# Turning the router's logits on VectorE, out of PSUM, instead of on ScalarE and TensorE

## Chip, cores and metric

One Trainium2 chip (trn2), one core. The metric is device time in microseconds of the whole program, one launch that holds both layers. Lower is better.

## What is computed

The input is x with 128 sequences of 32 tokens and 512 features, 4096 tokens in all, in fp32. Layer 0 adds to x a linear layer and a mixture of low-rank adapters: each token's two best experts of eight are chosen by a router. Layer 1 adds a gated MLP (512 to 1376 to 512) with an adapter of rank 16 for each sequence. Cut to layer 0, which the change touches:

```python
base = einsum('btd,od->bto', x, W)
logits = einsum('btd,ed->bte', x, Wr)               # 8 experts
logits = logits + one_hot(language_ids, 8) * 5.0
topw, topi = top_k(logits, 2)
weights = softmax(topw)
gates = sum(one_hot(topi, 8) * weights[..., None], axis=-2)
h = einsum('btd,erd->bter', x, A)                   # 8 x 16 ranks
x = x + base + 2.0 * einsum('bter,bte,eor->bto', h, gates, B)
```

Layer 1 is `x + down(silu(gate(x)) * up(x))` with its low-rank terms.

## The kernel before

Layer 0 runs over 8 chunks (`NCH`) of 512 tokens (`N`), layer 1 over 32 tiles of 128 tokens. Every fp32 operand is split into a high and a low part in fp32r (ScalarE's copy makes the high part, VectorE's subtraction at L710 the low one, helper `lo`), and a product is three matmuls, high by high (L1091), high by low (L1092) and low by high (L1093). All of it is written out by hand, engine by engine; each engine runs its own instructions in program order, and semaphores order them across engines. No planner decides anything.

In one chunk of layer 0 TensorE does this:

- `router(c)` (L1105, L1106): 8 matmuls that sum the logits into `rot[:, 1, :]`. The 8 experts stand there in the partitions, twice (for the high and low parts of the router's weights, together 16 rows), and the tokens along the free dimension.
- four products of three matmuls for h, into `rot[:, 0, :]`. In front of the third, TensorE waits for `logitT_copied`; behind it, it turns the logits: four transposes of 16 by 128 (L1122), which write `aux` with the tokens in the partitions, and raise `logit_turned`.
- 16 products for the base, four to each bank of `acc`. In front of the last bank (m = 3) it waits for `gates_done` and turns the gates into `rot[:, 2, :]` (L1133); behind them it raises `base_summed`.
- four products of the gated h (`hg`) with B, behind a wait for `hg_lo_done`; then `router(c + 1)`.

ScalarE copies `rot[0:16, 1, :]` into `logitT` (L503 for chunk 0, L594 for the others) for TensorE to turn. In a chunk it also copies h (`h_sb`, L564), takes the exponential `ex` (L566), makes the high parts of up to four pieces of layer 1's weights (`split_hi`), of `hg` (L580) and of the next chunk's x (`x_hi`, L587), copies the result out (`y_out`, L591), and issues the load of x for a later chunk (L512), behind the copy L594.

VectorE's order in a chunk is: a part of the plan that groups layer 1's sequences by adapter (`PLAN`, chunks 1, 2, 3 and 5; 16 to 32 short instructions, each waiting for the one before), the gates from L909 to L942 (14 instructions, most of them waiting for the one before), the low parts of the weights' pieces (`split_lo`), the product of h and gates (`hg_sb`, L948), its low part `hg_lo`, and the four low parts `x_lo` of the next chunk's x. The two additions at L909 and L912 read the turned logits in `aux`.

The adapters' pieces are split in two buffers, `parts`, and SyncE stores them to DRAM from there (L280, L285, L288). ScalarE waits for the store of a buffer's last piece before it overwrites the buffer (`parts_stored`). Two of these stores carry the piece `bdn` to `bd_scratch` in chunk 3, and ScalarE waits for them in chunk 4 (L535). VectorE's work on that piece, and then `hg_sb`, stand behind this.

```python
BEFORE, BEHIND = (0,) * 8, (2, 4, 4, 4, 4, 4, 3, 0)      # pieces of weights split in each chunk
PLAN = {1: plan_counts, 2: plan_first, 3: plan_bins, 5: plan_batches}
```

## Time and profile before

| | |
|---|---|
| median of 3 runs | 986.99 us (986.78 to 991.52) |
| the profiled execution's own time | 991.3 us |
| its span | 989.8 us |
| granted clock, mean over the span | 0.999 |
| TensorE matmul busy | 974.5 us, 98% |
| VectorE busy | 416.6 us, 42% |
| ScalarE busy | 217.6 us, 22% |
| GpSimd busy | 236.4 us, 24% |

The profiled execution lies with the slowest of the three runs. Layer 0 takes the first 170 us of its span, about 19.4 us for a chunk. Shares over the whole span say little about layer 0; read its chunks one by one. In the timeline a row has its start, its duration, the engine and line, and in brackets how long the engine was idle before it and what ended that. Matmuls overlap: the distance from one start to the next is what one costs.

### The profile page before, as it was taken

How to read it: one execution, taken by the hardware profiler on the slowest of the kernel's cores; microseconds unless marked ns; L12 is line 12 of the kernel's file. 1: busy time of each engine (PE TensorE's matmuls, PEld its weight loads, DVE VectorE, ACT ScalarE, POOL GpSimd, SP SyncE). 2: the span in 40 equal slices, each digit the busy share in tenths (PEclk: the TensorE clock that was granted, in tenths of full speed). 3: DMA queues.
4: the chain of work that ended last, by engine and by line, in shares of the span. 5: the costliest groups of instructions: out<-in, count | busy, mean ns of one | idle time of the engine just before them, and what ended most of it. 6: DMA issues, size and time to landing. Idle time of an engine off the chain costs nothing.

```text
span 989.8 us, 18337 instructions
## 1 busy us (share of the span) xinstructions
PE 974.5 (98%) x5476; PEld 873.1 (88%) x5476; DVE 416.6 (42%) x958; ACT 217.6 (22%) x331; POOL 236.4 (24%) x455
## 2 busy tenths in 40 slices
PE   7999999999999999999999999999999999999997
PEld 5878788899999999999999999999999999999997
DVE  5786654443333333333333333333333333333332
ACT  4544444221111111111111111111111111111111
POOL 2001101232222222222222222222222222223112
PEclk9999999999999999999999999999999999999999
DMA  7789977877666666776666666767666666666643
GB/s 281 277 278 212 328 269 230 227 190 198 187 186 192 193 190 192 193 193 193 190 177 191 184 189 185 191 182 193 188 188 191 179 185 182 188 182 195 174 142 99
DMA packets 156979, 197.58 MB, mean 200 GB/s; under 512 B 88403, under 2 KB 117844, under 8 KB 155540
## 3 DMA queue, kind: packets, MB, share of 16 engines
q1 hardware_dynamic: 110304, 99.36, 37.7%
q10 hardware_dynamic: 29092, 53.05, 17.4%
q0 software_dynamic: 17552, 44.79, 14.2%
q8 instruction: 15, 0.25, 0.1%
q14 instruction: 16, 0.13, 0.1%
HBM read 137.48 MB, written 59.64 MB: 199 GB/s over the span
## 4 chain that ended last, share of the span: by engine, by line
PE 94%; DMA 3%; DVE 2%; issue 0%; ACT 0%; SPq 0%; DVEq 0%; ACTq 0%
PE acc L1188 26%; PE rot L1091 9%; PE rot L1092 9%; PE rot L1093 9%; PE acc L1091 7%; PE acc L1092 7%; PE acc L1093 7%; PE aux L1091 4%; PE aux L1092 4%; PE aux L1093 4%; DMA bd_scratch<-parts 2%; PE rot L1165 2%; PE aux L1165 1%; PE acc L1165 1%; PE rot L1173 1%; DMA a_sb<-a 1%
## 5 line engine op out<-in xcount | busy, mean ns | idle before, releaser
L1188 PE MATMUL acc<-wd,z_hi 128*128 128x272 f32 x1364 | 227.7, 288 | 0.0
L1188 PEld LDWEIGHTS acc<-wd,z_hi 128*128 128x128 f32 x1364 | 195.0, 188 | 0.8
L1091 PE MATMUL rot<-wg,xs_hi 128*128 128x480 f32 (+3 forms) x384 | 145.1, 378 | 0.0
L1092 PE MATMUL rot<-wg,xs_hi 128*128 128x480 f32 (+3 forms) x384 | 144.0, 375 | 0.0
L1093 PE MATMUL rot<-wg,xs_lo 128*128 128x480 f32 (+3 forms) x384 | 143.8, 374 | 0.0
L1188 PE MATMUL acc<-wd,z_lo 128*128 128x272 f32 x682 | 140.8, 287 | 0.0
L482 POOL DMA_DIRECT2D out<-res x124 | 62.2, 502 | 202.2 <-DVE res L1020 189.6
L1188 PEld LDWEIGHTS acc<-wd,z_lo 128*128 128x128 f32 x682 | 106.4, 188 | 0.0
L450 POOL DMA_DIRECT2D xt_in<-x_scratch x128 | 69.0, 539 | 155.0 <-issue 155.0
L458 POOL DMA_DIRECT2D res<-xt_scratch x124 | 68.7, 555 | 74.1 <-DMA out<-res 69.0
L543 ACT CAST xs_hi<-xt_in 128x512 fp32r<-128x512 f32 x32 | 19.8, 620 | 299.2 <-issue 292.1
L710 DVE TENSOR_TENSOR xs_lo<-xt_in,xs_hi 128x512 fp32r<-128x512 f32 x32 | 22.1, 692 | 146.9 <-ACT xs_hi L543 146.9
L1093 PEld LDWEIGHTS rot<-wg,xs_lo 128*128 128x128 f32 x384 | 72.1, 188 | 10.2
L1092 PEld LDWEIGHTS rot<-wg,xs_hi 128*128 128x128 f32 x384 | 72.1, 188 | 9.5
L1091 PEld LDWEIGHTS rot<-wg,xs_hi 128*128 128x128 f32 x384 | 72.2, 188 | 8.8
L1091 PE MATMUL aux<-wg,xs_hi 128*128 128x512 f32 (+2 forms) x192 | 74.1, 386 | 0.8 <-issue 0.8
L1000 DVE TENSOR_TENSOR s_sb<-s_sb,rot 128x384 f32<-128x384 f32 (+2 forms) x48 | 30.3, 630 | 105.8 <-PE rot L1165 82.9
L644 ACT CAST z_hi<-z 128x1408 fp32r<-128x1408 f32 x31 | 42.5, 1372 | 137.7 <-DMA z<-act_scratch 137.7
L1092 PE MATMUL aux<-wg,xs_hi 128*128 128x512 f32 (+2 forms) x192 | 72.7, 379 | 0.0
L1093 PE MATMUL aux<-wg,xs_lo 128*128 128x512 f32 (+2 forms) x192 | 72.6, 378 | 0.0
L1092 PE MATMUL acc<-wg,xs_hi 128*128 128x512 f32 (+2 forms) x192 | 71.3, 371 | 0.0
L1093 PE MATMUL acc<-wg,xs_lo 128*128 128x512 f32 (+2 forms) x192 | 71.1, 370 | 0.0
(235 smaller groups left out, 1452.8 us busy)
## 6 DMA issues: line engine op xcount, KB each, us to landing
act_scratch<-y ACTq DMA_DIRECT2D x31, 704.0 KB, 4.2
z<-act_scratch ACTq DMA_DIRECT2D x124, 176.0 KB, 4.4
b_sb<-b_scratch SPq DMA_DIRECT2D x128, 128.0 KB, 2.6
b_sb<-b_scratch SPq DMA_DIRECT2D x128, 120.0 KB, 2.4
b_sb<-b_scratch SPq DMA_DIRECT2D x128, 96.0 KB, 2.4
adn_sb<-adn_scratch SPq DMA_DIRECT2D x64, 176.0 KB, 4.8
x_scratch<-y_out SPq DMA_DIRECT2D x8, 1024.0 KB, 5.2
xt_in<-x_scratch POOLq DMA_DIRECT2D x128, 64.0 KB, 2.3
```

The source lines that it names most:

```text
L450: pool.dma_start(xt_in[:, q].rearrange("p k t -> p (k t)"), x1_dram[bass.ds(b // PCH, 1), :, bass.ds(b % PCH * (KD * SEQ), KD * SEQ)].rear ...
L458: pool.dma_start(to[SEQ * j:SEQ * j + SEQ], turned[j]).then_inc(done, 16)
L482: pool.dma_start(out_v[bass.ds(b, 1)].rearrange("n t d -> (n t) d"), res[SEQ * q:SEQ * q + SEQ].rearrange("p g c -> p (g c)")).then_inc(ou ...
L543: nc.scalar.copy(xs[s][0][:].rearrange("p k (b t) -> p b k t", b=BPT), xt_in[:]).then_inc(xs_hi_done, 1)
L644: nc.scalar.copy(z_hi[:].rearrange("p f (g b) -> p g f b", g=BPT), z[:]).then_inc(z_hi_done, 1)
L710: nc.vector.tensor_tensor(out, x, hi.bitcast(F32), ALU.subtract).then_inc(done, 1)
L1000: nc.vector.tensor_tensor(h1, h1, up_ps[par][:, 0:FN[fb]], ALU.mult).then_inc(h1_done, 1)
L1091: nc.tensor.matmul(out, wh, xh, start=first, stop=False, skip_group_check=True)
L1092: nc.tensor.matmul(out, wh, xl, start=False, stop=False, skip_group_check=True)
L1093: return nc.tensor.matmul(out, wl, xh, start=False, stop=last, skip_group_check=True)
L1165: nc.tensor.matmul((gate_ps, up_ps)[g][(s + fb) % 2][:, first:first + FN[fb]], st[:, g], b_sb[:, at:at + FN[fb]], start=False, stop=True, ...
L1188: mm = nc.tensor.matmul(down_ps[h], part[:, f], wd[:, w, h * DH:(h + 1) * DH], start=(f == 0 and part is z_hi and w == 0), stop=False, ski ...
```

## The change

ScalarE's copy of the logits and TensorE's four transposes go, in all 8 chunks, and with them the semaphore `logitT_copied` and the tile `logitT`. VectorE waits for `logitT_summed` and transposes the logits itself, reading PSUM: four instructions, each on 32 partitions by 128 elements (four blocks of 32 by 32). Number q takes tokens 32q to 32q+31 of every 128 and writes them to partitions 32q to 32q+31 of `logit_t`. VectorE then waits for all four, and the two additions read `logit_t` in SBUF. TensorE waits for the four transposes in front of `router(c + 1)`, which overwrites the bank they read. ScalarE's load of x (L512) no longer stands behind the copy.

```diff
--- before.py
+++ after.py
@@ -138,7 +138,7 @@
         h_sb = sb("h_sb", [P, N], where=only0)
         hg_sb = sb("hg_sb", [P, N], where=only0)
         hg_hi, hg_lo = pair("hg", [P, N], only0)
-        logitT = sb("logitT", [2 * E0, N], where=only0)
+        logit_t = sb("logit_t", [P, SUB, SEQ], where=only0)
         lower = sb("lower", [P, E0, E0], where=only0)
         lang_sb = sb("lang_sb", [P, NCH * SUB], I32, only0)
         expert_no = sb("expert_no", [P, E0], I32, only0)
@@ -212,7 +212,7 @@
         x_landed = [sem("x_landed0"), sem("x_landed1")]
         x_hi_done, x_lo_done = sem("x_hi_done"), sem("x_lo_done")
         h_summed, h_copied = sem("h_summed"), sem("h_copied")
-        logitT_summed, logitT_copied, logit_turned = sem("logitT_summed"), sem("logitT_copied"), sem("logit_turned")
+        logitT_summed, logit_turned = sem("logitT_summed"), sem("logit_turned")
         gate_step, shifted, ex_done = sem("gate_step"), sem("shifted"), sem("ex_done")
         gates_done, gates_turned = sem("gates_done"), sem("gates_turned")
         hg_done, hg_hi_done, hg_lo_done = sem("hg_done"), sem("hg_hi_done"), sem("hg_lo_done")
@@ -499,8 +499,6 @@
                     nc.scalar.copy(wr_both[:, :, 0:E0], wr_sb[:]).then_inc(w0_hi_done, 1)
             act.wait_ge(a0_landed, 16)
             nc.scalar.copy(a0_hi[:], a0_sb[:]).then_inc(w0_hi_done, 1)
-            act.wait_ge(logitT_summed, 1)
-            nc.scalar.copy(logitT[:], rot[0:2 * E0, 1, :]).then_inc(logitT_copied, 1)
             for m in range(KD):
                 act.wait_ge(w0_eye, m + 1)
                 cols = slice(m * P, (m + 1) * P)
@@ -589,12 +587,9 @@
                 for m in range(KD):
                     act.wait_ge(l0_summed, KD * c + m + 1)
                     nc.scalar.copy(y_out[:, :, m], acc[:, m].rearrange("p (b t) -> p b t", b=PCH)).then_inc(x1_ready, 1)
-                if c < NCH - 1:
-                    act.wait_ge(logitT_summed, c + 2)
-                    nc.scalar.copy(logitT[:], rot[0:2 * E0, 1, :]).then_inc(logitT_copied, 1)
-                    if c + 3 < NCH:
-                        act.wait_ge(x_lo_done, KD * (c + 2))
-                        load_x(c + 3)
+                if c + 3 < NCH:
+                    act.wait_ge(x_lo_done, KD * (c + 2))
+                    load_x(c + 3)
             def silu(i, s, fb):
 
                 n, par = NB * i + fb, (s + fb) % 2
@@ -903,9 +898,14 @@
                 if c in PLAN:
                     PLAN[c]()
                 dve.wait_ge(gate_step, g0)
-                dve.wait_ge(logit_turned, c + 1)
-
-                shares = aux[:, 0:SUB * 2 * E0].rearrange("p (s two e) -> p s two e", s=SUB, two=2)
+                dve.wait_ge(logitT_summed, c + 1)
+
+                for q in range(P // SEQ):
+                    nc.vector.transpose(logit_t[SEQ * q:SEQ * q + SEQ],
+                                        rot[0:SEQ, 1, :].rearrange("p (s q t) -> p s q t", s=SUB, q=P // SEQ)[:, :, q]).then_inc(logit_turned, 1)
+                dve.wait_ge(logit_turned, P // SEQ * (c + 1))
+
+                shares = logit_t[:, :, 0:2 * E0].rearrange("p s (two e) -> p s two e", two=2)
                 nc.vector.tensor_tensor(logit[:], shares[:, :, 1], bias[:, c * SUB:(c + 1) * SUB, :],
                                         ALU.add).then_inc(gate_step, 1)
                 dve.wait_ge(gate_step, g0 + 1)
@@ -1112,16 +1112,7 @@
                 if c == 0:
                     pe.wait_ge(w0_lo_done, 2)
                 for k in range(KD):
-                    if k == 2:
-                        if c == 0:
-                            pe.wait_ge(consts_done, 3)
-                        pe.wait_ge(logitT_copied, c + 1)
                     mm = product(rot[:, 0, :], both((a0_hi, a0_lo), k), both(X, k), k == 0, k == KD - 1)
-                    if k == 2:
-                        for s in range(SUB):
-                            turned = nc.tensor.transpose(aux[:, 2 * E0 * s:2 * E0 * (s + 1)], logitT[:, s * P:(s + 1) * P],
-                                                         ident[0:2 * E0, 0:2 * E0])
-                        turned.then_inc(logit_turned, 1)
                 mm.then_inc(h_summed, 1)
                 for m in range(KD):
                     if c == 0:
@@ -1142,6 +1133,7 @@
                     product(acc[:, m], both((b0_hi, b0_lo), slice(m * P, (m + 1) * P)), both((hg_hi, hg_lo)),
                             False, True).then_inc(l0_summed, 1)
                 if c < NCH - 1:
+                    pe.wait_ge(logit_turned, P // SEQ * (c + 1))
                     router(c + 1)
 
             pe.wait_ge(split_lo_done, N_WGU)
```

The two places where the order changes, with the semaphores that each row waits for. The first is VectorE in chunk 1, behind the last steps of `plan_counts`. Before:

```order
L806 TENSOR_SCALAR col<-index 32x1 [waits plan_step]
L807 SCALAR_TENSOR_TENSOR col<-col 32x1 [waits plan_step]
L909 TENSOR_TENSOR logit<-aux,bias 128x32 [waits logit_turned,gate_step,plan_step]
L912 TENSOR_TENSOR logit<-logit,aux 128x32 [waits gate_step]
L914 TENSOR_REDUCE top<-logit 128x4 [waits gate_step]
```

And with the change:

```order
L801 TENSOR_SCALAR col<-index 32x1 [waits plan_step]
L802 SCALAR_TENSOR_TENSOR col<-col 32x1 [waits plan_step]
L904 STREAM_TRANSPOSE logit_t<-rot 32x128 [waits logitT_summed,gate_step,plan_step]
L904 STREAM_TRANSPOSE logit_t<-rot 32x128 x3
L909 TENSOR_TENSOR logit<-logit_t,bias 128x32 [waits logit_turned]
L912 TENSOR_TENSOR logit<-logit,logit_t 128x32 [waits gate_step]
```

Four transposes stand in front of the gates; three of the four have no wait of their own. The second place is TensorE in a chunk's products for h (here chunk 0). Before:

```order
L1091 MATMUL rot<-x_hi,a_hi 128x512 [waits logitT_copied,consts_done]
L1092 MATMUL rot<-x_lo,a_hi 128x512
L1093 MATMUL rot<-x_hi,a_lo 128x512
L1122 MATMUL aux<-ident,logitT 128x16 x4
L1091 MATMUL rot<-x_hi,a_hi 128x512
L1092 MATMUL rot<-x_lo,a_hi 128x512
L1093 MATMUL rot<-x_hi,a_lo 128x512
L1091 MATMUL acc<-x_hi,w_hi 128x512 [waits w0_lo_done]
```

And with the change:

```order
L1091 MATMUL rot<-x_hi,a_hi 128x512
L1092 MATMUL rot<-x_lo,a_hi 128x512
L1093 MATMUL rot<-x_hi,a_lo 128x512
L1091 MATMUL acc<-x_hi,w_hi 128x512 [waits w0_lo_done]
```

The transposes and the wait for ScalarE's copy are gone, and the matmuls of h run on without a break.

## Rows read from the trace of the kernel before

**Rows 1.** The page: busy us by engine, share of the span, instructions.

```profile
PE 974.5 (98%) x5476; PEld 873.1 (88%) x5476; DVE 416.6 (42%) x958; ACT 217.6 (22%) x331; POOL 236.4 (24%) x455
```

**Rows 2.** TensorE's waits over the span: in total us, times, longest.

```profile
PE acc L1091 <- DVE hg_lo L710: 2.3, 2, 2.0
```

**Rows 3.** Timeline, TensorE, chunk 1: start us, us, what [idle before].

```profile
33.17 0.39 PE L1092 MATMUL rot<-x_lo,a_hi 128*128 128x512 f32 x1
33.40 0.39 PE L1093 MATMUL rot<-x_hi,a_lo 128*128 128x512 f32 x1
...
34.07 0.50 PE L1091 MATMUL rot<-x_hi,a_hi 128*128 128x512 f32 x1
...
34.64 0.40 PE L1093 MATMUL rot<-x_hi,a_lo 128*128 128x512 f32 x1
```

**Rows 4.** Waits, first 180 us: VectorE for the turned logits, us, times, longest.

```profile
DVE logit L909 <- PE aux L1122: 12.1, 4, 3.9
```

**Rows 5.** VectorE's transposes by shape: us in total, mean ns, idle before.

```profile
L1009 DVE STREAM_TRANSPOSE y<-s_sb 128x384 f32<-128x384 f32 x63 | 36.4, 578 | 3.4
...
L1013 DVE STREAM_TRANSPOSE y<-s_sb 128x96 f32<-128x96 f32 x31 | 7.3, 234 | 0.0
```

**Rows 6.** Timeline, VectorE: four short calls without a wait; two that wait.

```profile
11.46 0.90 DVE L725 TENSOR_TENSOR w_sb<-w_sb,ident 128x128 f32<-128x128 f32 x4 [1.27 <-DMA w_sb<-w]
...
55.59 0.23 DVE L849 STREAM_TRANSPOSE ids_row<-col 32x64 f32<-32x64 f32 x1
55.86 0.23 DVE L850 STREAM_TRANSPOSE ids_row<-col 32x64 f32<-32x64 f32 x1
```

**Rows 7.** Timeline, VectorE and TensorE, end of chunk 1.

```profile
43.70 0.69 DVE L948 TENSOR_TENSOR hg_sb<-h_sb,rot 128x512 f32<-128x512 f32 x1 [1.21 <-PE rot L1133]
45.07 0.69 DVE L710 TENSOR_TENSOR hg_lo<-hg_sb,hg_hi 128x512 fp32r<-128x512 f32 x1 [0.69 <-ACT hg_hi L580]
...
46.28 0.40 PE L1091 MATMUL acc<-hg_hi,b_hi 128*128 128x512 f32 x1
```

**Rows 8.** Timeline, VectorE and TensorE, end of chunk 2.

```profile
64.05 0.68 DVE L948 TENSOR_TENSOR hg_sb<-h_sb,rot 128x512 f32<-128x512 f32 x1
...
66.16 0.50 PE L1091 MATMUL acc<-hg_hi,b_hi 128*128 128x512 f32 x1 [0.33 <-DVE hg_lo L710]
```

**Rows 9.** Timeline, ScalarE, turn of chunk 2 to chunk 3.

```profile
64.76 0.62 ACT L580 CAST hg_hi<-hg_sb 128x512 fp32r<-128x512 f32 x1 [3.59 <-DVE hg_sb L948]
65.92 2.19 ACT L587 CAST x_hi<-x_in 128x512 fp32r<-128x512 f32 x4 [0.54 <-PE acc L1093]
...
71.11 0.38 ACTq L512 DMA_DIRECT2D x_in<-xT  x1
```

**Rows 10.** Timeline, VectorE, chunk 3.

```profile
83.05 0.69 DVE L948 TENSOR_TENSOR hg_sb<-h_sb,rot 128x512 f32<-128x512 f32 x1 [1.00 <-PE rot L1133]
```

**Rows 11.** Timeline, SyncE's DMA issues, and the tile bd_scratch.

```profile
80.95 1.37 SPq L285 DMA_DIRECT2D bd_scratch<-parts  x2
...
DMA to landing us min/median/max: 1.8/2.1/20.3
```

**Rows 12.** Windows: us, busy by engine, PEclk, DMA share, GB/s.

```profile
84.00:90.00 6.00, 6.00 (x27) 4.87 (x26) 3.19 (x5) 4.51 (x9) 0.00 (x0) 1.00 0.86 39
90.00:102.00 12.00, 12.00 (x56) 9.60 (x56) 5.78 (x16) 3.08 (x6) 1.08 (x2) 1.00 1.01 394
```

**Rows 13.** Timelines, ScalarE and TensorE, end of chunk 4.

```profile
102.04 1.05 ACT L535 CAST parts<-stage 128x1024 fp32r<-128x1024 f32 x1 [5.59 <-DMA bd_scratch<-parts]
...
107.17 0.50 PE L1091 MATMUL acc<-hg_hi,b_hi 128*128 128x512 f32 x1 [1.99 <-DVE hg_lo L710]
```

**Rows 14.** Timeline, VectorE, chunk 5.

```profile
124.11 0.69 DVE L948 TENSOR_TENSOR hg_sb<-h_sb,rot 128x512 f32<-128x512 f32 x1 [1.14 <-PE rot L1133]
```

**Rows 15.** Windows as in rows 12: TensorE's first 9 us, and the next.

```profile
5.45:14.38 8.93, 8.29 (x17) 5.04 (x18) 5.61 (x12) 5.49 (x10) 2.27 (x4) 1.00 0.72 232
14.38:23.31 8.93, 8.93 (x43) 7.46 (x43) 7.75 (x20) 2.84 (x5) 1.06 (x2) 1.00 1.01 380
```

## The prediction

> **What bounds the kernel now.** I read the page first: TensorE is busy 98% of the span [rows 1], so what counts is its own time and the places where it waits. Its waits come next. In layer 0 it waits twice for `hg_lo`, 2.3 us together and 2.0 of it at one place [rows 2]. Everything the change touches lies in the first 170 us; layer 1, over 800 us, keeps every instruction and should only move in time. So the account runs chunk by chunk and follows three things: when TensorE gets to the products of `hg`, when VectorE has `hg_lo` ready, and when a store lands on which VectorE hangs. It is made against the profiled execution, 991.3 us.
>
> **What TensorE gives up.** Two matmuls of h start 0.23 us apart (33.17 to 33.40). Without the transposes the third start behind 33.40 would come 0.69 later; it comes at 34.64, 1.24 later [rows 3]. So the four transposes and the uneven start behind them cost 0.55 us a chunk. Over 8 chunks that is 4.4 us, or 0.45%, the most that the removal can give. ScalarE's copies give nothing of their own: ScalarE stands waiting for other engines in the same stretch [rows 9].
>
> **What VectorE takes on.** The trace has no transpose of 32 by 128. The nearest by size take 0.234 us at 96 elements and 0.578 at 384 [rows 5]; the line between them gives 0.27 at 128. Short calls without a wait between them start 0.225 us apart (four in 0.90). Transposes that each wait for the last one start 0.27 apart and last 0.23 [rows 6], so a wait adds 0.04. If the four overlap as the first kind do, they take 3 x 0.19 + 0.27 + 0.04, about 0.9 us; one after the other 4 x 0.31, about 1.25. I take 1.0 us a chunk, nearer the first, since three of the four have no wait, and keep both for the range. Were reading PSUM or 32 partitions far worse, the 384-element row bounds it: 4 x 0.58, or 2.3 us.
>
> A rule of the Trainium skill speaks for the upper end (VectorE: DVE Perf Modes, Two Vector instructions with no wait between them): an instruction whose output starts in another group of 32 partitions than the last one's is held until all earlier ones have finished, and here each of the four writes another group. By it the price would be 1.25 and the forecast below 0.5 us higher. The short calls of [rows 6] all write the same partitions, so they don't test it.
>
> **Chunks 0 and 1.** VectorE had 1.21 us to spare ahead of `hg_sb` in chunk 1. It starts chunk 1 0.55 earlier (chunk 0's transposes are gone) and works 1.0 longer, so it is 0.45 late, while TensorE brings the gates 1.10 earlier: 1.21 - 0.45 - 1.10 is -0.34. Behind it `hg_lo` ends at 45.76 and is used at 46.28 [rows 7], and these 0.52 us cover it. TensorE is 1.10 us ahead and loses nothing.
>
> **Chunk 2.** Here the cover is gone: VectorE has no idle time ahead of `hg_sb`, and TensorE already waits 0.33 us at 66.16 [rows 8], because the plan's short instructions fill VectorE. Its x comes 1.10 earlier and it works 1.0 longer, so the products of `hg` start at 66.06, only 0.10 earlier. TensorE would have been there 3 x 0.55 earlier and now waits 0.33 + 1.65 - 0.10, about 1.9 us. Nearly the whole saving of three chunks is gone.
>
> **Chunk 3.** `hg_hi` ended at 65.38, but `x_hi` had to wait for TensorE until 65.92 [rows 9]. Now `hg_hi` ends at 65.28 and `x_hi` follows at once, 0.64 earlier. VectorE, full again, is 0.64 early and works 1.0 longer, so 0.36 late. Its idle time ahead of `hg_sb` was 1.00 us [rows 10]; 0.36 goes to the delay and 0.65 to TensorE, which comes 0.10 + 0.55 sooner. That is just used up, and TensorE keeps its 0.65.
>
> **Chunk 4.** The stores to `bd_scratch` are issued at 80.95, behind VectorE's splits, and land 20.3 us later [rows 11]. Meanwhile the DMA engines move 39 GB/s for 6 us and then run full at 394 [rows 12]. ScalarE waits 5.59 us for that landing, VectorE for ScalarE, and TensorE stands 1.99 us until 107.17 [rows 13]. The stores now leave 0.36 late. I let them land as much later, since the row nearest to the question is the store's own: the `hg` product starts at 107.53, 0.4 us later than before. Were the landing fixed by the backlog, it would be 107.17; were the hold gone, 105.18 - 0.10 - 1.10, or 103.98. The gates of chunk 4 now start some 2 us earlier (VectorE waited up to 3.9 us for the turned logits [rows 4]), which brings nothing, as the store is what ends last.
>
> **Chunks 5 to 7.** Three times 0.55 is gained on a start that is 0.36 late: 1.3 us ahead. In chunk 5 the plan's data, and the 1.0 us of transposes behind them, make VectorE some 1.1 late (a wait for the turned logits of 0.3 goes), and TensorE comes 0.19 early; together that just exceeds VectorE's 1.14 us ahead of `hg_sb` [rows 14], and the cover behind `hg_sb`, as in chunk 1, takes the rest. In chunks 6 and 7 the former wait of 3.9 us covers the transposes. The new wait ahead of `router(c + 1)` costs nothing: the transposes end over 10 us before it.
>
> **The sum.** Layer 0 ends 1.3 us sooner and layer 1 moves with it: 990.0 against the profiled 991.3. The median of the three runs, 987.0, lies 4.3 below that execution, with the two faster ones, and gives 985.7. That is 0.13%, while 0.5% is about what a measurement of this kernel can tell from no change.
>
> **Rivals.**
>
> *More is left, because the store does not hold chunk 4.* For it: the 39 GB/s look like an accident of one moment, and runs at 987 may not have it. Then only chunk 2 is lost and five chunks gain 0.55: 0.10 + 2.75, 984.1. If those runs had the hold and it goes, 1.99 more: 982.1.
>
> *All of TensorE's time is gained.* That needs VectorE to keep up in chunk 2, against its zero idle time: 982.6.
>
> *Slower, by TensorE's clock.* The place is chunk 4. TensorE gets there 1.20 earlier and leaves 0.36 later, so it stands 3.55 us instead of 1.99. Behind 1.99 us the matmuls came back at full rate. At the start of the program, out of a standstill of 5.45 us, 17 matmuls fall into 8.93 us (with one wait of 0.6) and 39, beside the transposes, into the next 8.93 [rows 15]: some 0.43 us apart and 0.23, the rates of 1.2 and of 2.4 GHz (the column of the clock does not show it there). If 3.55 us is enough for the clock to fall, the same 9 us cost 9 x (1 - 0.23/0.43) = 4.2 us: 989.9. The Trainium skill (TensorE: Matmul & The Clock Gate, Why this matters for your kernels) warns of idle gaps between bursts of matmuls for this reason. Against it: the rows hold no stall in mid-kernel after which the matmuls slowed down.
>
> *Slower, by the load of x.* L512 is issued when ScalarE's copy is through (71.11 in chunk 2 [rows 9]). Without the copy it leaves 1 to 2 us sooner, and in chunk 3 it then shares the DMA engines with the `bd_scratch` stores. If its 1 MB and the 1 MB of the x1 store went first, at 394 GB/s they would put the landing off by up to 5 us: 990.7.
>
> *The transposes cost 2.3 us each chunk.* Then chunk 2 loses 1.3 us more, and the store and chunk 5 as well: about 989.
>
> **Chances.** Forecast 0.42; no hold by the store 0.25; full gain 0.05; clock 0.15; load of x 0.07; costly transposes 0.06. The range, 982.3 to 990.3, runs from just under the full gain to just over the clock case; it leaves out the hold that vanishes and the load of x. Faster by over 0.5% (below 982.1) needs the former and a little more: 0.06. Slower by over 0.5% (above 991.9) needs two of the slow cases at once: 0.05. The rest, 0.89, lies within.
>
> **What would show it.** Right: no L1122 rows and an even 0.23 us through the products of h; four transposes in about 1.0 us; a wait of TensorE of 1.6 to 2.2 us ahead of the `hg` product in chunk 2, of over 3 us in chunk 4, and none in the other chunks; VectorE's 12.1 us of waits [rows 4] shrunk. Wrong: a wait of TensorE in chunks 3 or 5 (the transposes cost more), no wait in chunk 4 (the store is no hold), matmuls 0.43 apart behind a wait (clock), or another length of layer 1.

## The result and the profile after

The changed kernel takes 993.09 us (median of 9 runs, 988.19 to 996.11), the kernel before 988.20 in the same comparison (9 runs, 986.78 to 991.52). The ratio is 1.0049, with a 95% interval of 1.0028 to 1.0069: about half a per cent slower, and outside the range of the prediction. The profiled execution took 995.52 us, 2.4 above the median of its nine; its span is 994.0, 4.2 more than before, at a mean granted clock of 0.993.

The page of the changed kernel, busy time and the row of the granted clock:

```profile
PE 970.7 (98%) x5444; PEld 871.1 (88%) x5444; DVE 426.1 (43%) x990; ACT 213.3 (21%) x323; POOL 236.4 (24%) x455
...
PEclk9999799999999999999999999999999999999999
```

TensorE is busy 3.8 us less than in [rows 1] and VectorE 9.5 more. The 7 is the fifth slice of 24.9 us, 99 to 124 us, where the granted clock fell; in the others it did not. TensorE's waits over the span (us in total, times, longest) show the same place:

```profile
PE acc L1091 <- DVE hg_lo L705: 11.2, 3, 8.0
```

In [rows 2] that was 2.3 us, twice. TensorE's timeline has the three, in chunks 0, 2 and 4, each ahead of the products of `hg` with B. I call the first of these matmuls the third product, as it stands behind the products for h and for the base:

```profile
25.93 0.47 PE L1091 MATMUL acc<-hg_hi,b_hi 128*128 128x512 f32 x1 [0.87 <-DVE hg_lo L705]
...
66.02 0.50 PE L1091 MATMUL acc<-hg_hi,b_hi 128*128 128x512 f32 x1 [2.29 <-DVE hg_lo L705]
...
111.85 0.79 PE L1091 MATMUL acc<-hg_hi,b_hi 128*128 128x512 f32 x1 [7.99 <-DVE hg_lo L705]
112.44 0.63 PE L1092 MATMUL acc<-hg_lo,b_hi 128*128 128x512 f32 x1
...
115.85 0.59 PE L1091 MATMUL acc<-hg_hi,b_hi 128*128 128x512 f32 x1
116.28 0.39 PE L1092 MATMUL acc<-hg_lo,b_hi 128*128 128x512 f32 x1
...
173.11 0.37 PE L1091 MATMUL rot<-wg,xs_hi 128*128 128x448 f32 x1
```

The two executions differ from the start on. In the kernel before the matmuls for chunk 0's h start 0.43 us apart up to 13.82, in the changed one 0.23 apart from 10.60 on. By their spacing these are the two levels of the clock, 1.2 and 2.4 GHz, though the column of the granted clock shows 1.00 in both. Chunk 0's first base matmul starts at 15.52 before and at 13.14 with the change; of these 2.38 us the transposes make some 0.55, by [rows 3]:

```profile
15.52 0.39 PE L1091 MATMUL acc<-x_hi,w_hi 128*128 128x512 f32 x1
13.14 0.49 PE L1091 MATMUL acc<-x_hi,w_hi 128*128 128x512 f32 x1
```

The rest is not the change's doing. Five of the kernels profiled below have the kernel before's chunks 0 to 2. In three of them this matmul starts at 13.87 to 14.08, and chunk 2's third product at 64.53 to 64.75; in the other two it is 16.07 and 16.17, and 66.71 and 66.82. The changed kernel's chunk 2 hardly follows its start: 66.02 to 66.42 behind an early one (five profiles), 66.47 and 66.55 behind a late one. So at 66.02 TensorE is 0.14 us ahead of [rows 8], but some 1.3 us or more behind what the kernel before does with a start as early. `hybrid5`, which leaves chunks 0 to 4 as before, has it here:

```profile
64.53 0.50 PE L1102 MATMUL acc<-hg_hi,b_hi 128*128 128x512 f32 x1 [0.32 <-DVE hg_lo L713]
```

Between these two executions the loss is in chunk 4. The third product starts at 111.85, 4.68 us later than in [rows 13]. The next ten starts take 4.43 us, up to 116.28; before, the same ten took 2.43, from 107.17 to 109.60. These are the 2.00 us of the clock. The rows of the kernel before:

```profile
109.60 0.39 PE L1092 MATMUL acc<-hg_lo,b_hi 128*128 128x512 f32 x1
...
168.25 0.37 PE L1091 MATMUL rot<-wg,xs_hi 128*128 128x448 f32 x1
```

From then on the change gives back: layer 1's first matmul is at 173.11, against 168.25 before, so of 6.68 us 1.82 were regained in the rest of chunk 4 and chunks 5 to 7, 0.6 a chunk. Layer 1 starts 4.86 late and the span ends 4.2 late; in layer 1 the kernel before had one wait of 0.76 us without a visible releaser that this one has not.

Why the third product is late stands in ScalarE's timeline, in the rows of the tile `bd_scratch` and in SyncE's DMA issues:

```profile
106.71 1.04 ACT L533 CAST parts<-stage 128x1024 fp32r<-128x1024 f32 x1 [9.79 <-DMA bd_scratch<-parts]
...
DMA to landing us min/median/max: 1.8/2.1/24.3
...
81.62 1.38 SPq L285 DMA_DIRECT2D bd_scratch<-parts  x2
```

The stores left 0.67 us later than in [rows 11] and took 24.3 us to land in place of 20.3. ScalarE, which waits for them ahead of its next piece, started 4.67 late. That makes up the 4.68. The windows of 6 us show what the DMA engines did meanwhile (columns: window, busy us of each engine, granted clock, DMA share, GB/s):

```profile
78.00:84.00 6.00, 6.00 (x30) 4.93 (x30) 5.26 (x8) 2.40 (x3) 2.14 (x4) 1.00 1.10 83
84.00:90.00 6.00, 6.00 (x27) 4.83 (x26) 3.38 (x6) 4.12 (x8) 0.00 (x0) 1.00 0.84 31
90.00:96.00 6.00, 6.00 (x28) 4.94 (x27) 5.53 (x19) 1.68 (x4) 0.00 (x0) 1.00 0.74 242
96.00:102.00 6.00, 6.00 (x30) 4.99 (x29) 1.39 (x2) 0.92 (x1) 1.08 (x2) 1.00 1.04 414
```

As in [rows 12], the queues are occupied but almost nothing moves; the recovery comes in the third window. Into the recovery two loads of weights are issued by GpSimd, at 96.46 and 98.47:

```profile
96.46 0.54 POOL L430 DMA_DIRECT2D stage<-bgu  x1 [12.90 <-DVE parts L705]
98.47 0.53 POOL L430 DMA_DIRECT2D stage<-wgu  x1 [1.47 <-DVE wg L705]
```

Before they were issued at 98.27 and 99.41. They wait for pieces 14 and 15 to be split on VectorE, and those come earlier because chunk 4's gates do. From 92 to 104 us the loads' queue moved 2.54 MB and the stores' 1.15; in the kernel before, 1.74 and 2.19. The next store of an adapter's piece, to `b_scratch`, leaves sooner too, at 96.19 and not 98.00.

What VectorE pays stands in its timeline in chunk 4 and in the rows of the tile `logit_t`:

```profile
89.81 1.32 DVE L904 STREAM_TRANSPOSE logit_t<-rot 32x128 f32<-32x128 f32 x4 [1.51 <-PE rot L1106]
91.17 0.19 DVE L909 TENSOR_TENSOR logit<-logit_t,bias 128x32 f32<-128x32 f32 x1
```

```profile
L904 DVE STREAM_TRANSPOSE logit_t<-rot x32: 298/306/311, 16.1 to 157.5; 32x128 f32<-32x128 f32 x32
...
  PE rot L1106: 8.0, 4
```

One transpose takes 0.306 us and four take 1.32 up to the last one's end, 1.36 up to the next instruction: one after the other, without overlap. The wait of [rows 4] has shrunk from 12.1 to 8.0 us.

### The profile page after: what moved, and what is told of

It reads as the page before. It is cut to its first block, busy times and chain, and to the rows that moved or that the text cites. A ratio compares the mean times of both kernels' runs of the same rounds, so it can differ in the third digit from the quotient of the medians.

```text
span 994.0 us, 18303 instructions
## 1 busy us (share of the span) xinstructions
PE 970.7 (98%) x5444; PEld 871.1 (88%) x5444; DVE 426.1 (43%) x990; ACT 213.3 (21%) x323; POOL 236.4 (24%) x455
## 4 chain that ended last, share of the span: by engine, by line
PE 90%; DVE 5%; DMA 3%; issue 1%; ACT 0%; SPq 0%; DVEq 0%; ACTq 0%
PE acc L1180 26%; PE rot L1092 9%; PE rot L1091 9%; PE rot L1093 9%; PE acc L1091 6%; PE acc L1092 6%; PE acc L1093 6%; PE aux L1091 4%; PE aux L1092 4%; PE aux L1093 4%; DMA bd_scratch<-parts 2%; PE rot L1157 2%; PE aux L1157 1%; PE acc L1157 1%; DMA w_sb<-w 1%; PE rot L1165 1%
## 5 line engine op out<-in xcount | busy, mean ns | idle before, releaser
L1000 DVE TENSOR_TENSOR s_sb<-s_sb,acc 128x512 f32<-128x512 f32 (+2 forms) x48 | 30.3, 632 | 97.5 <-PE acc L1157 79.2
```

The lines of the kernel that those rows point to most:

```text
L1000: nc.vector.tensor_tensor(h1, h1, up_ps[par][:, 0:FN[fb]], ALU.mult).then_inc(h1_done, 1)
```

## The experiments

Each ratio is to the kernel before, measured beside it on the same chip, with its 95% interval. The median of before was 988.2 to 989.6 us in these comparisons.

### Each half of the change alone

`b_dve` is the kernel before with four transposes on VectorE whose results nobody uses (and one memset at the start, which the cut leaves out):

```diff
+                for q in range(4):
+                    nc.vector.transpose(tied[SEQ * q:SEQ * q + SEQ]...[:, 0:P],
+                                        above[0:SEQ]...[:, 0:P]).then_inc(spared_done, 1)
                 dve.wait_ge(logit_turned, c + 1)
```

> The kernel before, TensorE's transposes and ScalarE's copy kept, with four transposes of 32 by 128 added on VectorE ahead of its wait for the turned logits (SBUF to SBUF, each to another group of 32 partitions; their output isn't used). It is the price of VectorE's part alone. Theory B (1.35 us on VectorE where it is full is the loss): TensorE's wait in chunk 2 goes from 0.33 to about 1.7, the stores leave later, and it is 4 us or more slower than before, as much as the change with its own saving added back. Theory A (the early gates and the loads that follow them make most of it): 1.5 to 3 us slower, since in chunk 4 VectorE's wait for the turned logits hides the four.

Measured: 1.0079 (1.0062 to 1.0096). That is theory B's side: 4 us or more by VectorE's part alone. `a_no_turn` is the changed kernel without them: the transposes and the waits on them are left out, and the gates come from zero logits and the bias.

```diff
-                for q in range(P // SEQ):
-                    nc.vector.transpose(logit_t[SEQ * q:SEQ * q + SEQ], ...).then_inc(logit_turned, 1)
-                dve.wait_ge(logit_turned, P // SEQ * (c + 1))
+                dve.wait_ge(logit_turned, 1)
...
-                    pe.wait_ge(logit_turned, P // SEQ * (c + 1))
```

> The changed kernel without VectorE's four transposes: logit_t is filled with zeros once, so all gates are the bias's alone. It is TensorE's saving alone, with the gates as early as in the changed kernel. By the forecast's sum, 4.4 us less TensorE work and nothing added: 0.9955 of before, if chunk 4's store does not hold longer. If theory A is right and the early gates bring the loads forward, TensorE waits 3 us or more in chunk 4 all the same, and it is 1 to 2 us faster than before at most.

Measured: 1.0001 (0.9979 to 1.0022), 984.97 to 995.70 us over 12 runs. So VectorE's part costs 7.8 us alone, TensorE's brings nothing that can be measured alone, and together they cost 4.9. TensorE's timelines of `b_dve` and then of `a_no_turn`:

```profile
67.44 0.50 PE L1096 MATMUL acc<-hg_hi,b_hi 128*128 128x512 f32 x1 [1.66 <-DVE hg_lo L711]
112.08 0.80 PE L1096 MATMUL acc<-hg_hi,b_hi 128*128 128x512 f32 x1 [5.62 <-DVE hg_lo L711]
```

```profile
63.86 0.50 PE L1089 MATMUL acc<-hg_hi,b_hi 128*128 128x512 f32 x1 [0.93 <-DVE hg_lo L705]
104.86 0.50 PE L1089 MATMUL acc<-hg_hi,b_hi 128*128 128x512 f32 x1 [3.14 <-DVE hg_lo L705]
```

With VectorE unburdened, chunk 4 still has a wait, of 3.14 us: TensorE comes earlier and the stores do not land earlier by as much (20.5 us behind their issue). Both profiled executions began early (13.39 and 14.10 for chunk 0's first base matmul), so the kernel to set beside them is `hybrid5`, with 64.53 in chunk 2 and 104.78 in chunk 4. Against that `b_dve` is 2.9 us late in chunk 2, and `a_no_turn` 0.7 early there and level in chunk 4, where the hold has taken all that TensorE had saved. The profiled execution of `a_no_turn` took 987.6 us; its other runs reach 995.7, so this bound is wide.

### What one transpose costs

`a_one_group` is the changed kernel with all four transposes written to the first 32 partitions, two to each of two tiles, and zero logits in place of the turned ones.

```diff
-                    nc.vector.transpose(logit_t[SEQ * q:SEQ * q + SEQ],
+                    nc.vector.transpose((above, tied)[q // 2][0:SEQ]...[:, P * (q % 2):P * (q % 2) + P]...,
```

> The changed kernel, with all four transposes written to the first 32 partitions (of the tiles above and tied), and logit_t filled with zeros once: same instructions, same sizes, but no change of the group of 32 partitions from one to the next. If a change of group makes each wait for the last (0.345 us from one to the next in the changed kernel's profile), the four now start 0.25 us or less apart and take 1.1 us or less together. If a transpose of 32 by 128 out of PSUM simply takes 0.34 us, they take 1.3 us as before.

One run: 992.89 us. VectorE's timeline:

```profile
90.37 0.50 DVE L905 STREAM_TRANSPOSE above<-rot 32x128 f32<-32x128 f32 x2 [1.52 <-PE rot L1107]
90.80 0.46 DVE L905 STREAM_TRANSPOSE tied<-rot 32x128 f32<-32x128 f32 x2
91.30 0.19 DVE L910 TENSOR_TENSOR logit<-logit_t,bias 128x32 f32<-128x32 f32 x1
```

Four take 0.93 us from the first start to the next instruction, against 1.36. So the 0.43 us are the price of four different groups of 32 partitions. By the rule that the prediction weighed (the Trainium skill, VectorE: DVE Perf Modes, Two Vector instructions with no wait between them) an instruction whose output starts in another group than the last one's is held until all earlier ones have finished. The trace agrees: the changed kernel's transposes last 0.306 us and start 0.345 apart. TensorE's wait in chunk 4 is in the table below.

### The landing of the stores in chunk 4

Three kernels go at what puts it off. `a_loads_held` holds GpSimd's loads back until the stores have landed, `a_x_late` puts the load of x where it was, and `a_plan_later` stores the plan a chunk later:

```diff
             for n in range(NP):
+                if n == 18:
+                    pool.wait_ge(parts_stored[0], 16 * stored_before(16))
                 load_piece(n)
```

```diff
                 if c + 3 < NCH:
+                    act.wait_ge(logitT_summed, c + 2)
                     act.wait_ge(x_lo_done, KD * (c + 2))
```

```diff
-PLAN = {1: plan_counts, 2: plan_first, 3: plan_bins, 5: plan_batches}
+PLAN = {1: plan_counts, 2: plan_first, 3: plan_bins, 6: plan_batches}
...
-                if c == 3:
+                if c == 4:
                     store_plan()
```

> The changed kernel, but GpSimd's loads of pieces 18 and on wait until the stores to bd_scratch have landed. Theory A1 (chunk 4's gates start earlier, so these 1.0 MB of loads leave 1.8 us earlier than before and share the DMA engines with the stores): the landing comes 2 us or more sooner than 106.7, the wait of 8.0 us shrinks to about 5.5. Theory A2 (the landing is late because the DMA engines' stretch of 5 to 50 GB/s ends 1.7 us later): the landing stays within 1 us.

> The changed kernel, with ScalarE's load of x behind the router's last matmul again, as before the change (it leaves about 2 us later). If the load of x is what puts off the stores' landing: landing 2 us sooner and the kernel 2 us faster than the changed one. If not: within 1 us of the changed kernel.

> The changed kernel, with the plan's small stores to DRAM (4 to 16 bytes a packet) and all that follows them one chunk later, so that they no longer leave just ahead of the stores of chunk 3. Theory L1 (the small stores cause the stretch of 5 to 50 GB/s at 82 to 92 us): that stretch moves to about 97, the stores to bd_scratch land within 12 us instead of 24, TensorE waits under 1 us in chunk 4, the clock stays, and it is 5 us or more faster than the changed kernel. Theory L2 (the stretch comes from the stores of the adapters' pieces themselves): it stays at 82 to 92 and nothing changes.

| | ratio (interval) | stores issued | load after | landed after | wait of TensorE in chunk 4 |
|---|---|---|---|---|---|
| kernel before | 1 | 80.95 | 17.3 | 20.3 | 1.99 |
| changed kernel | 1.0049 (1.0028 to 1.0069) | 81.62 | 14.8 | 24.3 | 7.99 |
| `a_loads_held` | 1.0023 (1.0008 to 1.0037) | 81.74 | 21.0 | 20.0 | 2.15 |
| `a_x_late` | 1.0039 (1.0021 to 1.0058) | 82.14 | 14.9 | 24.1 | 7.79 |
| `a_plan_later` | 1.0056 (1.0035 to 1.0077) | 82.01 | 14.9 | 10.9 | none |
| `b_dve` | 1.0079 (1.0062 to 1.0096) | 82.99 | 16.5 | 23.2 | 5.62 |
| `a_no_turn` | 1.0001 (0.9979 to 1.0022) | 78.41 | 15.3 | 20.5 | 3.14 |
| `a_one_group` | one run, 992.89 us | 81.76 | 14.8 | 20.9 | 4.22 |

The columns are us of the profiled execution; "landed after" counts from the issue of the stores to `bd_scratch`, and "load after" is the same for the first of the two loads above (96.46 in the changed kernel). With the loads held the landing is what it was before. By the ratios that is worth 2.6 us, with intervals that just overlap; in the profiled executions layer 1 starts 4.6 us sooner, at 168.53.

That the loads did it is not shown by this. In the profiled execution of `a_loads_held` 1.5 us were lost to the clock in chunk 2 (the last section has the rows), and VectorE split pieces 14 and 15 at 96.92 and 97.79, as late as in the kernel before (97.02 and 97.89) and 1.7 us later than in the changed one (95.21 for the first). So its loads would have left no earlier than before even without the hold. And two kernels have early loads and no late landing: `a_no_turn`, and `a_one_group`, whose loads leave at 96.59 and 97.72, 14.8 us behind the stores as in the changed kernel, and whose stores land 20.9 behind their issue (one execution each). What differs there is the slow stretch. Windows of the changed kernel, then of `a_one_group`:

```profile
90.00:92.00 2.00, 2.00 (x10) 1.64 (x9) 1.80 (x8) 0.00 (x0) 0.00 (x0) 1.00 0.38 32
```

```profile
90.00:92.00 2.00, 2.00 (x11) 1.61 (x10) 1.53 (x8) 0.00 (x0) 0.00 (x0) 1.00 0.78 260
```

So early loads alone do not put the landing off by 4 us. How much of it is the longer stretch, and how much the loads and the early store to `b_scratch` behind it, these runs do not separate.

The load of x, which in the changed kernel leaves 2.2 us earlier (88.34, not 90.50), has nothing to do with it: put back to 90.30, it leaves wait and landing alone. And the slow stretch follows the plan's four small stores, as the windows of `a_plan_later` show, where these leave at 93.77 and not at 76.50:

```profile
84.00:90.00 6.00, 6.00 (x28) 4.82 (x27) 3.19 (x5) 4.50 (x9) 0.00 (x0) 1.00 0.98 320
90.00:96.00 6.00, 6.00 (x28) 4.95 (x27) 5.27 (x19) 3.06 (x5) 0.00 (x0) 1.00 1.05 415
96.00:102.00 6.00, 6.00 (x30) 5.00 (x29) 4.14 (x5) 0.96 (x2) 2.15 (x4) 1.00 1.45 151
102.00:108.00 6.00, 6.00 (x27) 4.85 (x27) 3.42 (x6) 4.24 (x9) 0.00 (x0) 1.00 0.75 36
```

The 36 GB/s are now at 102 to 108, where 31 stood at 84 to 90. Nothing is won by it: other transfers stand in the stretch. ScalarE waits 3.62 us for a load of weights at 122.19, and TensorE 3.44 us in chunk 5 and 0.77 at layer 1's start. `b_dve` has no earlier gates, and its stores land 23.2 us behind their issue all the same. Its plan's stores leave at 77.87, and its slow stretch ends at 93 us, in place of 90 in the kernel before and 92 in the changed one.

### The clock

`a_busy` adds 24 matmuls of 512 columns in front of chunk 4's third product, with results that are written over:

```diff
+                if c == 4:
+                    for _ in range(24):
+                        nc.tensor.matmul(aux[:], wr_both[:, 0], w0_hi[:, 0], start=True, stop=True)
                 pe.wait_ge(hg_lo_done, c + 1)
```

> The changed kernel, with 24 matmuls of 512 columns more behind chunk 4's base (5.5 us at full clock, into aux, which nothing reads), so that TensorE stands for 2.5 us in chunk 4 instead of 8. If the fall of the granted clock behind the wait costs what its stretch says (10.2 us at half rate in the changed kernel's profile), this kernel is 2 to 4 us faster than the changed one, with the clock full behind chunk 4. If the clock is no part of it: the same time as the changed kernel.

```profile
103.74 5.75 PE L1133 MATMUL aux<-w_hi,wr_both 128*128 128x512 f32 x24
110.85 0.50 PE L1091 MATMUL acc<-hg_hi,b_hi 128*128 128x512 f32 x1 [1.36 <-DVE hg_lo L705]
111.19 0.39 PE L1092 MATMUL acc<-hg_lo,b_hi 128*128 128x512 f32 x1
111.42 0.40 PE L1093 MATMUL acc<-hg_hi,b_lo 128*128 128x512 f32 x1
```

TensorE's timeline keeps 0.23 us from start to start behind the wait, so the mechanism is right: the granted clock fell because TensorE stood. Layer 1's first matmul comes at 170.10, 3.0 us before the changed kernel's (1.0 of it from the landing, 2.0 from the clock). The runs don't show it: 1.0051 (1.0035 to 1.0066), 993.78 us. In its own profiled execution 1.9 of the 3.0 are left at the end of the span (992.1 against 994.0): it has a wait of 1.18 us without a visible releaser in layer 1. And the changed kernel's profiled execution is one of its slowest, so the pair shows more than the medians can. The rest is open.

### Other orders of the weights

These kernels change only the table of how many pieces are split in each chunk, on the kernel before (`b_`) and on the changed one (`a_`): BEHIND is (2, 4, 4, 4, 2, 4, 4, 1) in `late16`, (2, 4, 2, 4, 4, 4, 4, 1) in `spread`. `nohold` has (2, 4, 4, 4, 2, 4, 3, 0) with two pieces of BEFORE in chunk 5, `even` (2, 4, 2, 4, 2, 4, 4, 0) with two in chunk 5 and one in chunk 7.

> The kernel before, with pieces 16 and 17 split in chunk 6 order one place later (BEHIND 2,4,4,4,2,4,4,1), so that nothing in chunk 4 waits for the stores to bd_scratch. Theory A (the store is the hold of chunk 4): TensorE's wait of 2.0 us in chunk 4 is gone and the kernel gets about 2 us faster than before, 0.998. Theory B (the hold is VectorE's own work): the wait stays and nothing changes.

> The changed kernel with the same BEHIND 2,4,4,4,2,4,4,1. Theory A (all that the change loses comes by the store in chunk 4 and by the clock behind it): no wait in chunk 4, no fall of the clock, and 2 to 3 us faster than b_late16 (five chunks of 0.55 each, chunks 0 to 2 lost in chunk 2): about 983 to 984, 0.995 of before. Theory B (VectorE's 1.35 us a chunk cost by themselves): waits move to chunks 3, 5 and 6 and it is not faster than b_late16.

> The kernel before with BEHIND 2,4,2,4,4,4,4,1: two pieces fewer in chunk 2, everything later by two, no hold in chunk 4. Both theories: TensorE waits nowhere in layer 0 behind its start; about 2.3 us faster than before, 0.9975.

> The changed kernel with BEHIND 2,4,2,4,4,4,4,1. Theory A: neither chunk 2 nor chunk 4 holds TensorE, and the whole price of TensorE's transposes shows against b_spread: 0.55 x 8 = 4.4 us faster than it, about 0.993 of before. Theory B (the 1.35 us on VectorE cost by themselves): less than 2 us faster than b_spread, with waits of TensorE in two chunks or more.

> The kernel before, with pieces 16 and 17 split behind chunk 4's copy of the result instead of ahead of hg (BEFORE 2 in chunk 5, BEHIND 2 in chunk 4); no chunk gets a piece after chunk 6, which cost 5 us and the clock in the runs with BEHIND 1 in chunk 7. Theory A (the store to bd_scratch is the hold of chunk 4): TensorE's 2.0 us in chunk 4 are gone, 2 us faster than before, 0.998.

> The changed kernel with the same edit. Theory A (the loss is the store's hold in chunk 4 and the clock behind it): no wait in chunk 4, clock full up to the end, about 984: 9 us faster than the changed kernel and 2 to 3 us faster than b_nohold, with 2.3 us of waiting left in chunk 2. Theory B (VectorE's 1.35 us a chunk cost by themselves): not faster than b_nohold.

> The kernel before with BEFORE (0,0,0,0,0,2,0,1), BEHIND (2,4,2,4,2,4,4,0): two pieces fewer in chunk 2, two instead of four ahead of hg in chunk 4, and every piece at least most of a chunk behind the store of the one whose buffer it takes; the last piece goes at the start of chunk 7, 5 us sooner than in the late16 and spread runs. If the waits in chunks 2 and 4 are all that layer 0 loses: TensorE waits nowhere between 11 and 165 us, 2 to 3 us faster than before, 0.997. If the last piece is still too late, a wait at 165 to 172 us shows it.

> The changed kernel with the same schedule. If TensorE's 4.4 us are real and were eaten by waits: 3 to 4.5 us faster than b_even, and 5 us or more faster than the kernel before, 0.994. If VectorE's 1.35 us a chunk cost wherever they stand: no faster than b_even, with waits of TensorE in chunks 3 or 5.

| | on before | on the change | waits of TensorE on the change, us |
|---|---|---|---|
| `late16` | 1.0080 (1.0063 to 1.0098) | 1.0066 (1.0049 to 1.0083) | chunk 2 1.95, chunk 5 0.43, layer 1 5.22 |
| `spread` | 1.0110 (1.0087 to 1.0133) | 1.0117 (1.0096 to 1.0138) | 0.85, 0.34, chunk 4 7.17, layer 1 5.48 |
| `nohold` | 1.0046 (1.0031 to 1.0061) | 1.0034 (1.0019 to 1.0048) | 0.87, chunk 2 2.27, chunk 5 3.01 |
| `even` | 1.0093 (1.0079 to 1.0108) | 1.0063 (1.0049 to 1.0076) | 0.84, 0.36, chunk 5 2.96, layer 1 4.31 |

My expectations for the first six were wrong, as they had every one of these kernels faster than before. Chunk 4's hold was gone in both `late16` kernels; in the `spread` kernels it stayed (2.00 us in `b_spread`), against the expectation. In all four a piece in chunk 7 is stored last, GpSimd starts layer 1's loads behind all stores, and TensorE then waits 5 to 6 us at layer 1's start (5.78 in `b_late16`, at 172.57). `nohold` keeps chunk 7 free and moves the hold to chunk 5: in `b_nohold` ScalarE waits 4.12 us for a store to `b_scratch` and TensorE 2.86. The `even` pair missed as well: TensorE waits 3.47 us in chunk 5 of `b_even` and 2.90 at layer 1's start. What the pairs tell is the difference within each. Where chunk 4 holds TensorE (`spread`, and the kernels as given) the change brings nothing or costs 4.9 us. Where another place does, it seems to gain: 0.0014, 0.0012 and 0.0030 of the ratio, 1.4, 1.2 and 3.0 us, the first two within their intervals, the third (`even`) beyond them. Even that pair stays behind the kernel before.

### The change where it is covered

If the transposes on VectorE are only worth it where VectorE waits for the logits anyway, chunks 5 to 7 are the place. `hybrid5` is the kernel before in chunks 0 to 4 and the change in 5 to 7 (it turns into `above`, for space); `hybrid4_held` starts with chunk 4 and holds the loads, and `b_loads_held` is the kernel before with the loads held.

```diff
+ON_VECTOR = range(5, NCH)
...
+                    if c + 1 not in ON_VECTOR:
+                        nc.scalar.copy(logitT[:], rot[0:2 * E0, 1, :]).then_inc(logitT_copied, 1)
...
-                    if k == 2:
+                    if k == 2 and c not in ON_VECTOR:
```

> The kernel before in chunks 0 to 4, the changed one's way in chunks 5, 6 and 7 (no copy, no turning on TensorE, four transposes on VectorE into the tile above). Nothing that leads to chunk 4's hold is touched. If the loss of the changed kernel comes by VectorE in the chunks up to 4: 3 x 0.55 = 1.6 us faster than before, 0.998, no new wait of TensorE except up to 0.5 us in chunk 5. If the change costs in every chunk: slower than before.

> The same from chunk 4 on, with GpSimd's loads from piece 18 on held until the stores to bd_scratch have landed, so that chunk 4's earlier gates don't bring them forward. 2.2 us of TensorE's time go, the wait in chunk 4 stays or shrinks: 2 to 3 us faster than before, 0.997. If the loads are no part of it: as hybrid5 or slower.

> The kernel before with the loads held in the same way. If the loads that leave at 98 us put off the landing of the stores in the kernel before as well: landing 1 to 2 us sooner, the wait of 2.0 us in chunk 4 shrinks, 1 us faster, 0.999. If not: no difference.

| | ratio (interval) | median, us |
|---|---|---|
| `hybrid5` | 0.9986 (0.9974 to 0.9998) | 987.62 |
| `hybrid4_held` | 0.9991 (0.9980 to 1.0002) | 988.18 |
| `b_loads_held` | 1.0002 (0.9991 to 1.0013) | 988.84 |

TensorE's timeline of `hybrid5` in chunk 4 and at layer 1's start:

```profile
104.78 0.50 PE L1102 MATMUL acc<-hg_hi,b_hi 128*128 128x512 f32 x1 [1.23 <-DVE hg_lo L713]
...
164.39 0.37 PE L1102 MATMUL rot<-wg,xs_hi 128*128 128x448 f32 x1
```

From one to the other it is 59.61 us, and 61.08 in the kernel before: 1.47 us less for three chunks, with no wait in them. The medians differ by 1.9 us, the ratio is 0.14%. The interval only just excludes no change, and at less than 0.5% I call this version no slower than before. By the two ratios it is 0.6% faster than the changed kernel. Holding the loads alone gives nothing (`b_loads_held`: the stores land 21.0 us behind their issue, against 20.3). In `hybrid4_held` they land 20.3 behind it; TensorE waits 2.54 us in chunk 4, the matmuls behind that start 0.43 us apart, and the gain of 2 to 3 us that I expected is not there.

## Why the prediction was wrong

By its steps:

- **What TensorE gives up: right, a little small.** No row of L1122 is left and the matmuls of h start 0.23 us apart. From chunk 4's third product to layer 1 the changed kernel needs 1.82 us less (the clock's 2.00 apart), 0.6 a chunk and not 0.55. In one pair with a free chunk 4 (`even`) some of the gain reaches the result.
- **What VectorE takes on: mis-sized.** 1.36 us a chunk, not 1.0. I had rated the case of one after the other below the short calls of [rows 6], which all write the same partitions; `a_one_group` shows that those only price the case without a change of group, 0.93. (The four calls of [rows 6] last 0.284 us each, so they start 0.205 apart; the prediction read 0.225 and then put 0.19 into its sum without a row for it. With 0.205 the sum is 0.93.) The bound was 1.25, and by it the forecast was 0.5 us higher. It is most of why the stores left 0.67 us late and not 0.36; this term alone explains little of the miss.
- **Chunks 0 and 1: a wait more, no loss.** VectorE's idle time of 1.81 us ahead of `hg_sb` in chunk 0 is gone, and TensorE waits 0.87 at 25.93. TensorE was early by more than I had reckoned, because this execution came to the full clock some 1.8 us sooner at the start than the one that I had read, and the product still starts 1.0 us before its old time. That is luck, not the change. In chunk 1 nothing waits, as forecast.
- **Chunk 2: right in the mechanism, the number partly by luck.** Product forecast at 66.06, measured at 66.02; wait forecast 1.9, measured 2.29, since TensorE arrived earlier. VectorE sets the product, as forecast, and saving and cost cancel where the kernel before starts late, as in the profile that I had. Behind an early start the kernel before has it at 64.5 to 64.8, and there the change costs 1.3 us or more. The prediction knew of one start only.
- **Chunk 3: right.** No wait.
- **Chunk 4: the step that failed.** I let the stores land 20.3 us behind their issue as before, and wrote that the gates that come earlier in chunk 4 bring nothing. Measured: 24.3, and the third product 4.68 us later instead of 0.4. Two things changed with it, each with rows: the slow stretch of the DMA engines ended later (32 GB/s still at 90 to 92 us, 281 in the kernel before), and GpSimd's loads and a store to `b_scratch` left 1.8 us sooner, into the recovery. I had the rows for the second: GpSimd's issue at 98.27 in the kernel before, 3.8 us before ScalarE went on. I looked for competitors only in the load of x. What each is worth stays open: with the loads held the landing is 20.0 and TensorE's wait 2.15, but in that execution the loads would not have been early anyway; with loads as early and cheaper transposes (`a_one_group`) it is 20.9, and with later gates (`b_dve`) 23.2.
- **Clock: a rival that happened behind the failed step.** It was given a chance of 0.15, with 4.2 us. The wait was 7.99 us and not 3.55, and the clock cost 2.00.
- **Load of x: refuted**, by `a_x_late`. Full gain and no hold: refuted by the rows of chunks 2 and 4. Transposes at 2.3 us: refuted by the 1.36.
- **Chunks 5 to 7, layer 1: right.** No waits; layer 1 only moves in time.

The sum by what was measured: +4.68 us at chunk 4's third product (all that came before is in it), +2.00 for the clock, -1.82 behind it, -0.66 in layer 1 (0.76 of it the wait that is gone): +4.2 us of span, where -1.3 was forecast. Of the range, the error was to give chunk 4's landing no bound above: a landing 24 to 25 us behind the issue was beyond every case but the one that I had tied to the load of x. (The prediction's 0.89 is the chance of staying within 0.5%, between 982.1 and 991.9. It is not that of the range, which leaves out the load of x at 990.7.)

**Open.** Why the DMA engines move so little for 10 us behind the plan's four small stores: the runs show that the stretch follows them, not why. Why that stretch ends later in some executions, and how much of the late landing is the loads'. Why `a_busy`, whose profile has layer 1 begin 3 us sooner, is not faster by its median. Why `a_no_turn` spreads over 985 to 996 us. How many of the unprofiled runs of either kernel start early or late.

## What to carry to other kernels

Work that goes from a bound engine to an idle one is gained only where that engine waits in the same stretch: go through the stretches one at a time, and move it in those alone (`hybrid5`). A DMA's landing is no constant that moves along with its issue: list every transfer that can be in flight until it lands, with its time of issue before and after the change, those that get earlier among them, and give the landing a range of its own, in which a few us more cost a few us. Where a kernel holds back on a store, a gain upstream of that place is no gain, and may lengthen the hold (`a_no_turn` against `hybrid5`: level in chunk 4). And before two traces are compared stretch by stretch, compare their first microseconds: here one execution was 1.8 us ahead before the change had done anything.

## What the runs showed of the hardware

Small stores were followed by a long slow stretch: four stores of a few bytes a partition at 76.50 to 78.12 us, then 83 and 31 GB/s for 12 us with the queues at shares of 1.10 and 0.84, then 242 and 414. With the stores at 93.77 the same at 96 to 108, 151 and 36 GB/s.

The granted clock can fall behind a wait of little over 2 us, and not at once. In the changed kernel's chunk 2 TensorE stood 2.29 us and the clock stayed at 1.00 up to 72 us. In `a_loads_held` it stood 2.27 at the same place, four matmuls started 0.23 to 0.34 us apart, and then the next ones 0.43 apart. TensorE's timeline there:

```profile
66.15 0.50 PE L1093 MATMUL acc<-hg_hi,b_hi 128*128 128x512 f32 x1 [2.27 <-DVE hg_lo L707]
...
67.19 0.59 PE L1094 MATMUL acc<-hg_lo,b_hi 128*128 128x512 f32 x1
67.58 0.63 PE L1095 MATMUL acc<-hg_hi,b_lo 128*128 128x512 f32 x1
...
70.14 0.63 PE L1095 MATMUL acc<-hg_hi,b_lo 128*128 128x512 f32 x1
70.56 0.43 PE L1107 MATMUL rot<-x_hi,wr_both 128*128 128x512 f32 x1
```

Eight starts take 3.37 us, from 67.19 to 70.56, and at 0.23 they would take 1.84: 1.5 us lost behind a wait of 2.27. The wait of 2.27 us at that place in `a_plan_later` and the one of 3.14 in `a_no_turn` were not followed by such a stretch; the one of 2.15 in chunk 4 of `a_loads_held` was. The same holds at the start of the program: the matmuls came to a spacing of 0.23 us at 10.60 in one execution and behind 13.82 in another. Since the same wait can end either way, part of the spread of 5 to 10 us between runs of one kernel may come from here; that was not tested.

Four VectorE transposes of 32 by 128 that write four different groups of 32 partitions take 1.36 us, and 0.93 where the groups are the same (`a_one_group`, one execution). Reading PSUM or SBUF makes little difference: 0.306 us each from PSUM, 0.30 from SBUF in `b_dve`.
